# Layer 1 in one loop: feed-forward matmul groups of earlier tiles placed between the key blocks of the attention

**Trace summary.** One profiled execution on the slowest core, in us unless ns is written; L12 is line 12 of the kernel. 1 busy time (PEld: TensorE's weight loads), 2 busy tenths in 40 slices (PEclk: granted clock), 3 DMA queues, 4 the chain that ended last, 5 costly groups with the idle time before them and its releaser, 6 DMA issues.

```text
span 4617.8 us, 51998 instructions; the slowest of 8 cores (4590.2 to 4617.8 us)
## 1 busy us (share of the span) xinstructions
PE 3843.4 (83%) x16088; PEld 1475.3 (32%) x16088; DVE 2599.5 (56%) x3648; ACT 1587.1 (34%) x1746; POOL 767.4 (17%) x1128
## 2 busy tenths in 40 slices
PE   5887797772888889888368888999998589999998
PEld 2333343330333334333122222222222134444443
DVE  3433232232677777776565666667675066666664
ACT  3244544431223422243123444445555411111111
POOL 0101011122232323231212111000000001111111
PEclk9988898875989999999665555555555599999999
DMA  7566675655545555555741100000000233333332
GB/s 216 123 162 159 164 188 148 166 151 173 137 130 148 147 144 141 132 148 138 201 115 58 39 30 30 21 29 20 20 20 20 90 78 91 86 84 86 82 91 60
DMA packets 632492, 492.74 MB, mean 107 GB/s; under 512 B 528032, under 2 KB 552608, under 8 KB 631840
## 3 DMA queue, kind: packets, MB, share of 16 engines
q1 hardware_dynamic: 576928, 338.40, 29.5%
q10 hardware_dynamic: 55296, 151.02, 11.3%
HBM read 276.86 MB, written 83.89 MB: 78 GB/s over the span
## 4 chain that ended last, share of the span: by engine, by line
PE 53%; DVE 12%; DMA 10%; ACT 7%; issue 6%; SPq 5%; POOL 3%; DVEq 2%; ACTq 1%; POOLq 0%
PE psS L1224 11%; PE psP L1279 6%; PE psO L1279 5%; PE psP L880 5%; PE psS L859 5%; PE psO L786 5%; PE psS L389 4%; DMA xt<-xres 3%; DVE st L1248 3%; SPq L1269 3%; PE psP L786 2%; DMA b_pT<-b_pp 2%; DVEq L1025 2%; DVE h L1261 2%; PE psO L458 1%
## 5 line engine op out<-in xcount | busy, mean ns | idle before, releaser
L1224 PE MATMUL psS<-w1q,xqT 128*128 128x512 fp8e4 x4096 | 942.5, 391 | 240.4 <-DVE h L1234 118.2
L871 ACT ACTIVATE a_pT<-psS 128x1024 bf16<-128x1024 f32 x528 | 540.5, 1024 | 399.0 <-PE psS L859 331.5
L1224 PEld LDWEIGHTS psS<-w1q,xqT 128*128 128x128 bf16 x4096 | 407.6, 100 | 766.3 <-issue 316.9
L800 DVE TENSOR_REDUCE a_mx<-psO 128x1 f32<-128x512 f32 (+2 forms) x715 | 472.5, 679 | 227.1 <-PE psO L786 110.7
L1279 PE MATMUL psP<-w2q,hqT 128*128 128x512 fp8e4 x2048 | 452.8, 382 | 13.4 <-DMA hqT<-hq 13.4
L1279 PE MATMUL psO<-w2q,hqT 128*128 128x512 fp8e4 x2048 | 452.2, 382 | 0.0
L1241 ACT ACTIVATE h<-psS,st 128x1024 f32<-128x1024 f32 x128 | 142.5, 1114 | 718.8 <-PE psS L1224 675.9
L786 PE MATMUL psO<-a_kT,a_qT 32*128 32x512 bf16 (+3 forms) x770 | 342.6, 564 | 48.9 <-ACT a_z L941 42.0
L1248 DVE TENSOR_REDUCE st<-h 128x1 f32<-128x4096 f32 x64 | 282.8, 4419 | 178.1 <-ACT h L1241 112.5
L1239 ACT ACTIVATE h<-h 128x1024 f32<-128x1024 f32 x128 | 135.3, 1057 | 679.2 <-DVE h L1234 660.1
L880 PE MATMUL psP<-a_pT,a_vl 128*33 128x512 bf16 x1056 | 318.4, 610 | 13.2 <-ACT a_pT L871 13.2
(11 more groups left out here) (212 smaller groups left out, 4418.4 us busy)
## 6 DMA issues: line engine op xcount, KB each, us to landing
b_stg<-w1T ACTq DMA_DIRECT2D x64, 512.0 KB, 4.8
b_stg<-w2T ACTq DMA_DIRECT2D x64, 512.0 KB, 4.6
xt<-xres SPq DMA_DIRECT2D x64, 512.0 KB, 3.9
stg<-w1T ACTq DMA_DIRECT2D x64, 512.0 KB, 4.6
stg<-w2T ACTq DMA_DIRECT2D x64, 512.0 KB, 4.0
a_xt<-xres SPq DMA_DIRECT2D x64, 512.0 KB, 4.5
b_xt<-x SPq DMA_DIRECT2D x32, 512.0 KB, 5.1
b_xr<-x SPq DMA_DIRECT2D x32, 512.0 KB, 4.3
```

Of the source, the lines that this page charges most:

```text
L800: ring_free[k] = put("v", lambda e: e.tensor_reduce(out=m[:, heads[0]:heads[0] + nh, c:c + 1], in_=ps[:, 0:nh * w].rearrange("p (n w) -> p ...
L871: ex = put("s", lambda e: e.activation(out=pT[p][:], in_=stb[k], func=AF.Exp, bias=0.0, scale=1.0), [mm, pT_free[p]], "s")
L1224: mm = put("t", lambda e, half_=half_, dc=dc: e.matmul(ps[:, half_ * 512:half_ * 512 + 512], xqT[k][:, dc, :], w1q[:, dc, c * 1024 + half_ ...
```

**Timings so far.**

| | us |
|---|---|
| median of 3 runs | 4610.75 (4601.91 to 4679.75) |
| profiled execution | 4619.54 |
| its span, slowest core | 4617.8 (cores 4590.2 to 4617.8) |
| TensorE matmuls busy | 3843.4 (83%) |
| VectorE busy | 2599.5 (56%) |
| ScalarE busy | 1587.1 (34%) |
| GpSimd busy | 767.4 (17%) |

**Computes.**

```python
x = x + _layernorm(_L0_attn_ref(_layernorm(x), W))             # layer 0
x = x + _layernorm(_L0_ffn_ref(_layernorm(x), ...))
x = x + _layernorm(_L1_attn_ref(_layernorm(x), wq, wk_down, wv_down, wk_up, wv_up, wo))
x = x + _layernorm(_L1_ffn_ref(_layernorm(x), w1, w2))

def _L1_attn_ref(x, ...):            # causal, 8 query heads in 2 groups, latent width 32
    q = (x @ wq).reshape(B, T, 2, 4, 128)
    k = einsum('bkhl,ld->bkhd', (x @ wk_down).reshape(B, T, 2, 32), wk_up)
    v = einsum('bkhl,ld->bkhd', (x @ wv_down).reshape(B, T, 2, 32), wv_up)
    probs = softmax(where(causal, einsum('bqhrd,bkhd->bhrqk', q, k) * 128 ** -0.5, min))
    return einsum('bhrqk,bkhd->bqhrd', probs, v).reshape(B, T, 1024) @ wo

def _L1_ffn_ref(x, w1, w2):          # 1024 -> 4096 -> 1024
    h = gelu(act_quant(x) @ ternary(w1).T)     # act_quant: 8-bit, by the row's largest |x|
    return act_quant(h) @ ternary(w2).T
```

**Patch.** Layer 1 becomes one function. Its loop over query tiles does one tile of layer norm ahead (six tiles ahead, with a projection after every fourth), the attention steps, and after every step as many feed-forward groups of eight matmuls of earlier tiles as keep the shares of steps and groups equal. The feed-forward of a tile waits until the attention has stored that tile. One attention stage, its barrier, and the separate feed-forward stage are gone.

To fit into PSUM, the scores have one buffer of 1024 columns in place of two, and two "pairs" of 1024 columns are shared by the maximum units, the projections, the first feed-forward product and the small matmuls at a tile's end. A maximum unit now takes both head groups at once. The second product runs its two halves of 512 columns one after the other in one bank. The first product is copied from PSUM to SBUF by ScalarE, and one Gelu of 4096 columns follows. `hq`, `hqT` and the normed, transposed input have one buffer in place of two. Queries are kept for three blocks of 512 tokens.

```diff
+            pairs = [self.psS[:, 1024:2048], self.psO[:, 0:1024]]
+            stp = self.psS[:, 0:1024]
+            acc, f2 = self.psP[:, 0:512], self.psP[:, 512:1024]
+            def take():
+                k = min((k for k in range(2) if not pair_held[k]),
+                        key=lambda k: pair_used[k])
...
+                return k, pairs[k], list(pair_free[k])
...
-            stb = [self.psS[:, 0:1024], self.psS[:, 1024:2048]]
-            ring = [self.psO[:, 0:512], self.psO[:, 512:1024], self.psP[:, 0:512]]
...
+                def unit(r0, n, c, w, diag):
+                    k, ps, fr = take()
+                    v = ps.rearrange("p (g x) -> p g x", g=2)
+                    for j in range(n):
+                        for g in range(2):
...
+                            mm = put("t", lambda e, j=j, g=g: e.matmul(
+                                v[:, g, j * w:j * w + w],
+                                qd[g * 64:g * 64 + 32, r0 + j, q0:q0 + 128],
+                                kT2[g * 64:g * 64 + 32, c * 512:c * 512 + w], start=True,
...
+                    pair_free[k] = [put("v", lambda e: e.tensor_reduce(
+                        out=m[:, :, r0:r0 + n, c:c + 1],
+                        in_=v[:, :, 0:n * w].rearrange("p g (n w) -> p g n w", n=n),
...
                     mm = put("t", lambda e, g=g: e.matmul(
-                        stb[k][:, g * 512:g * 512 + 512],
+                        stp[:, g * 512:g * 512 + 512],
                         kT2[g * 64:g * 64 + 34, j * 128:j * 128 + 128],
...
-                stb_free[k] = ex
+                st_free[0] = ex
...
+            def f_second(f, e2):
+                for hc in range(32):
+                    mm = put("t", lambda e, hc=hc: e.matmul(
+                        f2, hqT[:, hc, :], w2q[:, hc, e2 * 512:e2 * 512 + 512],
...
+                    if hc % 8 == 7 and hc < 31:
+                        yield
...
+                f2_free[0] = put("s", lambda e: e.activation(
+                    out=z[:, e2 * 512:e2 * 512 + 512], in_=f2, func=AF.Copy, bias=0.0,
...
+            def feed_forward():
+                while 0 not in stored:
+                    yield 0
...
+                for f in range(NT + 1):
+                    if f < NT:
+                        for c in range(4):
+                            n, ps, fr = take()
+                            pair_held[n] = True
+                            for hh in range(2):
+                                for dc in range(8):
+                                    mm = put("t", lambda e, ps=ps, hh=hh, dc=dc, c=c, f=f:
+                                             e.matmul(
...
+                                if hh == 0:
+                                    yield 1
...
+                            ev = put("s", lambda e, hs=hs, ps=ps: e.activation(
+                                out=hs, in_=ps, func=AF.Copy, bias=0.0, scale=1.0),
+                                [mm, h_free[0]], "s")
+                            pair_held[n] = False
+                            pair_free[n] = [ev]
+                            if c < 3:
+                                yield 1
+                            if c == 1 and f + 1 < NT:
+                                while f + 1 not in stored:
+                                    yield 0
+                                f_load(f + 1)
+                            if c == 2 and f + 1 < NT:
+                                f_stats(f + 1)
+                        gel = put("s", lambda e, s=s: e.activation(
+                            out=h[:], in_=h[:], func=AF.Gelu, bias=0.0,
+                            scale=s[:, 9:10]), [ev, rs1[f]], "s")
+                        quant = f_quant_h(f, gel)
+                        if f + 1 < NT:
+                            f_quant_x(f + 1)
...
+                    if f >= 1:
+                        for _ in f_second(f - 1, 0):
+                            pass
+                        yield 5 if f < NT else 4
+                        for _ in f_second(f - 1, 1):
+                            next(quant, None)
+                            yield 1
+                        fin = f_scale(f - 1)
+                        yield 1
...
             for i in range(NT):
+                ln_next()
                 units, nc_ = max_units(i + 2) if i + 2 < NT else ([], 0)
...
                 for j in range(i + 1):
                     cur = st_step(i, j)
                     want = len(units) * (j + 1) // (i + 1)
                     while done < want:
                         units[done]()
                         done += 1
                     advance()
+                    steps += 1
+                    while not over and groups < 16 * NT * steps // total:
+                        n = next(ffn, None)
+                        if n is None:
+                            over = True
+                        elif n == 0:
+                            break
+                        else:
+                            groups += n
                     if prev is not None:
                         av_step(i, j - 1, *prev)
                     prev = cur
...
+                if (i + AHEAD) % 4 == 3 and i + AHEAD < NT:
+                    project((i + AHEAD) // 4)
             drain_side()
+            for _ in ffn:
+                pass
             self.barrier_q()
```

More of the change, by code:

```diff
@@ L526, in l0_attn, with layer1, sb @@
                 self.barrier_q()
-    def l1_attn(self):
+    def layer1(self):
         me, d, put = self, self.d, self.put
         with contextlib.ExitStack() as ph:
-            def sb(name, shape, dt):
-                return self.sb("a_" + name, shape, dt, ph)
-            qT2 = sb("qT2", [128, 4, T], BF16)
+            def sb(name, shape, dt, stack=ph):
+                return self.sb("a_" + name, shape, dt, stack)
+            w1q = sb("w1q", [128, 8, HID], F8)
+            w2q = sb("w2q", [128, 32, D], F8)
+            qT2 = [sb("qT2_%d" % k, [128, 4, 512], BF16) for k in range(3)]
             kT2 = sb("kT2", [128, T], BF16)
@@ L653, in l1_attn @@
                         func=AF.Copy, bias=0.0, scale=1.0), [mm], "s")
[L656 to L663, removed]
+            w1_rdy = [put("sy", lambda e, c=c: e.dma_start(
+                out=w1q[:, :, c * 1024:c * 1024 + 1024].bitcast(U8),
+                in_=d["wq1_1"].rearrange("p (c h) -> p c h", c=8)
+                [:, :, c * 1024:c * 1024 + 1024]), (), "w1c%d" % c, 16)
+                for c in range(4)]
@@ new lines, in layer1 @@
+            w2_rdy = put("sy", lambda e: e.dma_start(
+                out=w2q[:].rearrange("p c h -> p (c h)").bitcast(U8), in_=d["wq2_1"]),
+                (), "w2c", 16)
+            self.barrier_q()
+            wph.close()
+            xl = [sb("xl%d" % k, [128, D], F32) for k in range(2)]
+            xn = [sb("xn%d" % k, [128, D], BF16) for k in range(2)]
+            xnT = sb("xnT", [128, 8, 512], BF16)
+            lbn = [sb("lbn%d" % k, [128, 12], F32) for k in range(2)]
+            lst = [sb("lst%d" % k, [128, 4], F32) for k in range(2)]
@@ new lines, in layer1 @@
+            abn = [sb("abn%d" % k, [128, 12], F32) for k in range(2)]
+            ast = [sb("ast%d" % k, [128, 8], F32) for k in range(2)]
+            mx = [sb("mx%d" % k, [128, 2, 4, 8], F32) for k in range(2)]
+            ngm = [sb("ngm%d" % k, [128, 8], F32) for k in range(2)]
+            hl = [sb("hl%d" % k, [128, 2, 2, 4], BF16) for k in range(2)]
+            mT = [sb("mT%d" % k, [16, 128], BF16) for k in range(2)]
+            pT = [sb("pT%d" % k, [128, 1024], BF16) for k in range(3)]
@@ new lines, in layer1 @@
+            rcp = [sb("rcp%d" % k, [128, 4, 2], F32) for k in range(2)]
+            onT = [sb("onT%d" % k, [128, 2, 128], BF16) for k in range(2)]
+            xr = [sb("xr%d" % k, [128, D], F32) for k in range(2)]
+            za = sb("za", [128, D], F32)
+            NX = 3
+            xf = [sb("xf%d" % k, [128, D], F32) for k in range(NX)]
+            y = sb("y", [128, D], F32)
+            xq = sb("xq", [128, D], BF16)
+            xqT = [sb("xqT%d" % k, [128, 8, 128], BF16) for k in range(2)]
@@ new lines, in layer1 @@
+            h = sb("h", [128, HID], F32)
+            hq = sb("hq", [128, HID], BF16)
+            hqT = sb("hqT", [128, 32, 128], BF16)
+            zf = sb("zf", [128, D], F32)
+            fbn = [sb("fbn%d" % k, [128, 12], F32) for k in range(2)]
+            st = [sb("st%d" % k, [128, 24], F32) for k in range(4)]
+            sw = self.sw[1]
+            pairs = [self.psS[:, 1024:2048], self.psO[:, 0:1024]]
+            pair_free, pair_held, pair_used = [[], []], [False, False], [0, 0]
+            stp = self.psS[:, 0:1024]
@@ L692, in project @@
             def project(B):
[L693 to L696, removed]
+                wt = [xT[t] for t in range(4 * B, 4 * B + 4)]
                 cols = slice(B * 512, B * 512 + 512)
+                qd = qT2[B % 3]
+                k, ps, fr = take()
+                pair_held[k] = True
```

(90 more changed lines are left out.)

347 lines of the change are left out of this document (226 added, 121 removed).

**Estimate beforehand.** It took TensorE to bound both stages of layer 1. Mixed, with no engine above 1350 us, 75% efficiency and clock 0.9 gave 1800 us for 2190; with 60 us off for layer norms, 450 us less: 4160 us, range 3930 to 4450.

**After the run.** Run time went up by 3.7%.

The changed kernel takes 4781.17 us (median of 4 runs, 4754.64 to 4789.18) against 4610.93 us: a ratio of 1.0366, 95% interval 1.0313 to 1.0419. It is slower, where a gain of 10% was forecast. Its profiled execution took 4754.64 us, with core spans from 4696.4 to 4753.1 us.

What follows compares the result with a forecast made beforehand.

Steps and rivals of the forecast that it cites:

- The clock of the mixture decides: Layer 1: groups of full-array matmuls come between the small ones, no matmul is added, and the mixture's clock sets the time.
- the threat that the small matmuls hold it at 1.2 GHz: Layer 1's mixture stays at 1.2 GHz: TensorE needs 2650 us, kernel ends near 5050 us; chance of slower 0.12.
- TensorE's sum is 1325 us: Mixed layer 1: both feed-forward products about 900 us plus the attention's matmuls at 425 us, all at full clock.
- a clock of about 0.9: Granted clock assumed for the mixed layer 1, within the estimate of 1800 us in place of 2190.
- 75% efficiency: Allowance for three strictly ordered queues waiting for one another in layer 1, within the estimate of 1800 us.
- the forecast's 850: Attention matmuls of layer 1 at half clock in us: about 1050 less 200; 425 at full clock.
- 200 us off for maximum matmuls: Attention of layer 1: maximum matmuls become cheaper in pairs, estimated at 200 us off for all slots.
- No single engine needs more than 1350 us: Mixed layer 1: TensorE 1325 us, VectorE 1330 us, ScalarE about 900 us, all three queues strictly ordered.
- The 390 us that the forecast took from the two stages: Attention and feed-forward of layer 1, together 2190 us, were to take 1800 us when mixed.
- VectorE's 1330 us: VectorE's work in both stages of layer 1: 755 + 675 = 1430 us, less perhaps 100 for paired maxima.
- The added copies, some 140 us: ScalarE in layer 1: about 560 us attention, 170 us feed-forward, plus copies at 1.1 us each, about 900 us.
- Some 60 us off because most layer norms move into the loop: Layer 1: moving most layer norms into the mixed loop saves some 60 us beyond the gain from mixing.

Runs made afterwards that it cites:

- the spread kernel: The changed kernel with the first half of the second product (32 matmuls) given out in four groups of eight over four attention steps: 4860.88 us.

**Why the prediction was wrong.**

**The main cause.** The change pays before it gains, and gains little. With its buffers and instructions in place but no mixing at all, layer 1 took 163 us more than before (2569 against 2406 us on one core). The single score buffer is the greater part: put alone into the kernel before, it made layer 1 113 us longer and a step of the attention 1.88 in place of 1.62 us. A further 40 us came on behind the last exponential, where the feed-forward runs by itself. That these parts simply add, and that the buffer costs as much in the mixed loop, wasn't shown. The mixing then gave back only 54 us. It let the granted clock rise from 0.71 to 0.82 and so shortened TensorE's busy time by 120 us (2019 to 1899), but idle time rose by 65 us (425 to 490). The score matmuls waited less for the exponential than without mixing (138 against 186 us); longer became the waits for the maxima (152 against 66 us) and for ScalarE's copies of the first product (68 against 26 us). These short instructions now stand in one queue with the feed-forward's long ones (Gelu 3.7 us with two table loads of 1.28 us, a maximum of 4.4 us and two scalings of 2.4 us). With the three long VectorE instructions cut to an eighth, layer 1 fell by 93 us and the waits for the maxima to 113 us; without the Gelu it fell by 47 us. 163 - 54 is the 109 us by which layer 1 got longer on that core.

**"The clock of the mixture decides", with the threat that the small matmuls hold it at 1.2 GHz.** The step was right as far as it went. The clock rose to 0.82 in the loop and the kernel is not slower for the reason named. But it rose only in part: after long waits and in steps without feed-forward matmuls it stood at 1.2 GHz, and a group of eight matmuls that followed took 3.53 in place of 1.83 us. By the granted clock at each matmul, some 690 of the 1899 busy us in the loop ran at 1.2 GHz; without mixing it was some 1085 of 2019.

**"TensorE's sum is 1325 us", with a clock of about 0.9.** This is the step that failed. The sum put every matmul of the mixture at the full clock; with no engine above 1350 us and 75% efficiency the forecast then came to 1800 us, and read as idle time the missing quarter is 450 us. The loop took 2388 us: idle time was 490 us, near to that, but TensorE was busy for 1899 us. So 549 of the missing 588 us are busy time. The clock is the greater part of it: taking the 690 us at half, which is an estimate, the same matmuls make about 1210 + 345 = 1555 us, so about 345 us come from matmuls at 1.2 GHz. The other 230 us were missing from the sum at full clock, for three reasons that come to about 240 us by estimates from the traces. First, a pair of small matmuls does not halve with the clock: pairs follow one another at 0.54 us at 1.2 GHz and at 0.32 us at 2.4 GHz, which makes 500 and not 425 us of the forecast's 850. Second, the forecast took 200 us off for maximum matmuls that would run in pairs (118 us at the full clock), but two of them of different head groups already ran side by side before, 0.01 us apart. Third, the projections that moved into the loop were left out (49 us). Besides, the attention stage was taken 85 us too short: it runs 1255 us from the first to the last exponential, not 1170. The waits behind the long instructions are not all of it: with the hidden row's quantisation cut to an eighth, the Gelu left out and the matmuls spread evenly, the clock was 0.88 and layer 1 230 us shorter, but TensorE was still busy for 1766 us.

**"No single engine needs more than 1350 us ...: I take 75% efficiency".** As idle time of TensorE the guess was near (450 us against 490), but by luck. It was a guess about the waiting of three ordered queues for one another; the sentence before it named the single score buffer, the two pairs and the 4.4 us maximum, but put no price on any of them, and most of the idle time (425 us) was there without any mixing. What such waits cost through the clock had no price either. The trace of before had what a price of the buffer needs: score matmuls 0.6 us and an exponential 1.02 us, in one buffer one after the other, against a step of 1.62 us. With the changed kernel's own trace the ceiling of the gain can be estimated: a dense mixed step takes 2.80 us, a step and a group of eight apart 1.62 + 8 x 0.22 = 3.38 us, so perfect mixing saves 512 x 0.58 = 297 us. The 390 us that the forecast took from the two stages are more than that. VectorE's 1330 us were right (1327 us).

**"The added copies, some 140 us ..., about 900 us of ScalarE."** The sum was near (996 us in the loop), and beside the point: ScalarE was busy for 42% of the loop, and without the Gelu it had 197 us less to do and the layer became only 47 us shorter. The table loads, 61 of them in the loop at 1283 ns each, were overlooked: the loop switches between Exp and Gelu twice for each feed-forward tile, and a switch took 1.31 us from the end of one activation to the start of the next. The Trainium skill's page "ScalarE: Activation LUTs", section "Table sets: the hidden batching unit", tells to batch activations by table set. Its section "What ACT_TABLE_LOAD costs" gives 1283 ns for the load, as the traces do, and 2.66 us for a whole switch to another set. The traces show 1.31 us for it, and the measured figure holds here.

**"Some 60 us off because most layer norms move into the loop."** The time from the first weight load to the first exponential fell from 177 to 127 us, much as expected. But that work was moved, not removed.

**A loss at the end that wasn't seen.** The feed-forward of a tile has to wait until the attention has stored it and the next one. With the longest attention tiles last, the groups run out: from 4400 to 4600 us VectorE is busy for 45 us and the clock is 0.70, with bare steps of 1.87 us, and after the last exponential 107 us remain for the last feed-forward tiles.

What stays open: how the 50 us of the 163 beside the score buffer part between the single bank of the second product, the copies and the shared pairs (the 40 us behind the last exponential are a reading of the trace, not a run of their own); why the score matmuls wait 186 us for exponentials in the change without mixing and 93 us in the kernel before with one score buffer; and whether the same work in shorter pieces, in place of less work, would gain as much as leaving that work out did (230 us of layer 1).

**What to carry to other kernels.**

Before two stages are mixed to share an engine, price what the mixing takes from the buffers: put the smaller buffers into the old kernel first, which here is a one-line edit that shows most of the price. Work out the shared engine's busy time at the clock that the mixed steps will have, and with the measured rate of small matmuls at that clock. Then look at every queue, not at its sum: a short loop whose steps wait for 1 us instructions loses time when it shares an in-order engine with 4 us instructions, unless there is other work for the waiting engine at that moment. In this kernel spreading the matmuls evenly helped only with the long instructions gone; with them in place the burst beside them was worth 100 us.

**What the runs showed of the hardware.**

- Small matmuls in pairs gain 1.7 times, not twice, from the full clock: 0.54 us from pair to pair at 1.2 GHz, 0.32 us at 2.4 GHz, while eight matmuls of 128x512 go from 3.53 to 1.83 us.
- The attention alone stays at 1.2 GHz (0.50 granted) with TensorE busy for 359.64 of 400 us. With a group of eight full-array matmuls in the step the same attention matmuls run at 2.4 GHz in the dense stretch shown (3720.05 to 3722.85 us), and in the bare steps after the burst they are back at 1.2 GHz (pairs of 0.39 us become pairs of 0.61 us).
- Two activations from different tables stand 1.31 us apart (3809.92 to 3811.23 us in the spread kernel), 1.28 us of it the table load.
